# The prologue of a fused embedding, attention and feed-forward kernel: pixels loaded in halves, image 0 embedded alone, up and down weights turned inside image 0's slot

## The chip, the cores and the metric

The kernel runs on one core of a Trainium2 chip. The metric is the time of one execution in device microseconds (us), lower being better. Three runs of the kernel before took 1593.89, 1594.09 and 1595.01 us. Engines are named as in the profile: PE is TensorE, DVE is VectorE, ACT is ScalarE, POOL is GpSimd, SP is SyncE, which issues all loads and stores.

## What is computed

64 images of 3 x 224 x 224 pixels become 196 patches of 768 values each, which are projected to 256 values; a bias and position values are added, and 77 rows of text are appended. One attention layer and one gated feed-forward layer follow, both with a norm ahead and a residual:

```python
def reference(x, txt, W_embed, b_embed, pos_embed, Wq, Wk, Wv, w_gate, w_up, w_down):
    h = patches(x) @ W_embed + b_embed + pos_embed      # 64 x 196 x 256
    h = concatenate([h, txt], axis=1)                   # 64 x 273 x 256
    n = layernorm(h)
    q, k, v = n @ Wq.T, n @ Wk.T, n @ Wv.T
    y = softmax(q @ k.T) @ v + n
    h = h + y / norm(y)
    z = layernorm(h)
    hid = silu(z @ (w_gate / 127).T) * (z @ (w_up / 127).T)   # int32 weights, 768 hidden
    return h + hid @ (w_down / 127).T
```

## The kernel before, in words

Every operand of a product is split into a high part, rounded to the type fp32r by ScalarE, and a low part, the difference, by VectorE. A product is then three products (high by high, low by high, high by low; `mm3`, lines 617 to 619). So nearly every TensorE result goes PSUM, ScalarE copy (`hi_part`, line 1017), VectorE subtraction (`lo_part`, line 1275), and back to TensorE. Wq and Wk are multiplied with each other once, so that attention needs only one projection.

The program of each engine is written out by hand; nothing is scheduled by a tool. The work goes in slots, one for each image. A slot holds the image's attention from the scores on, the feed-forward layer of the image before, and the start of the next image (norm, transposes, projection). Pixels are loaded for pairs of images: 84 partitions (2 images x 3 channels x 14 rows of patches) by 3584 values. ScalarE moves them from `raw` to `pix` in four steps (`move_pixels`), TensorE transposes them in six blocks (`fill`, 28 transposes), and ScalarE and VectorE split them into `patches_T`. A pair's embedding is two products (`embed(0)`, `embed(1)`) of 18 matmuls of 392 columns, for both images at once. Three fills belong to each slot. The slots of images 0, 1 and 2 (`FIRST`, `SECOND`, `EVEN`) and the last ones are written out; between them a loop of four slots runs.

Transposes share two PSUM banks, `tp`. Each use of one has a number (`USE_...`, `Slot.use`), and a use waits until VectorE has split the use before the last one (`tp_split`).

Ahead of the first slot stands the prologue. SyncE loads the first pair's pixels whole, then w_embed, Wq, Wk, Wv, positions, bias, text, w_gate. The second pair's pixels wait for all four pixel moves. w_gate, w_up and w_down, int32, come one after the other into one buffer, `wint`, and VectorE casts each (lines 1437, 1445, 1454) before the next is loaded. TensorE does six fills, `embed(0)` for images 0 and 1, the product of Wq and Wk, Wv's transposes, `embed(1)`, transposes image 0's embedding back, does three fills of the second pair and w_gate's three groups of transposes (4 transposes of 128x128 each), the transposes of image 0's x, its projection, and the six groups of w_up and w_down. Image 0's slot has no feed-forward part. It ends with a flag: VectorE reduces the low parts of the three feed-forward weights (`largest_lo`, line 1428), TensorE transposes the result, and reads a flag; with all low parts zero, which whole numbers give, the rest of the program is a branch with two matmuls to a feed-forward product in place of three.

## Time and profile before

| | before |
|---|---|
| runs | 1593.89, 1594.09, 1595.01 us |
| profiled execution | 1594.42 us |
| its span | 1592.6 us |
| TensorE busy | 1537.0 us, 97% |
| VectorE busy | 1141.5 us, 72% |
| ScalarE busy | 960.6 us, 60% |
| POOL busy | 800.2 us, 50% |
| mean granted TensorE clock | 0.987 |

The span goes from the first to the last instruction of the profiled execution; 1.8 us of its time lie around it. Busy time is what an engine spends in its instructions. The granted clock is the share of TensorE's full speed that the throttle grants. Times in rows are counted from the start of the span.

### The profile page before, as it was taken

The numbers are of one execution on the slowest core, as the hardware profiler recorded it, in microseconds if no ns is written. First come the engines' busy times: TensorE is split into PE (matmuls) and PEld (weight loads), VectorE is DVE, ScalarE is ACT, GpSimd is POOL, SyncE is SP. The second block draws the span as 40 slices with busy tenths as digits, with TensorE's granted clock in tenths as the row PEclk, the third lists the DMA queues.
The fourth block names the chain that finished last, engine by engine and source line by source line (L and its number), as shares of the span: only waits on it lengthen the run. The fifth ranks groups of instructions, "written<-read, shape, count | busy, mean of one in ns | idle before, by whom it ended". The sixth has DMA issues, their size and how long they took to land.

```text
span 1592.6 us, 40257 instructions
## 1 busy us (share of the span) xinstructions
PE 1537.0 (97%) x11985; PEld 1506.5 (95%) x11985; DVE 1141.5 (72%) x3048; ACT 960.6 (60%) x2748; POOL 800.2 (50%) x1573
## 2 busy tenths in 40 slices
PE   4699999999999999999999999999999999999987
PEld 4699999999999999999999999999999999999986
DVE  3677777776767777677777777777676777767674
ACT  3466665675666666566666666567566666656553
POOL 1245545554644654554564554555464465455453
PEclk9799999999999999999999999999999999999998
DMA  6110212110121211112111021212012121111000
GB/s 171 45 42 17 60 48 58 47 52 27 36 61 49 57 46 36 40 41 61 49 49 45 20 58 47 58 45 53 22 41 61 49 57 46 33 43 42 30 19 16
DMA packets 44159, 74.78 MB, mean 47 GB/s; under 512 B 7060, under 2 KB 41176, under 8 KB 41432
## 3 DMA queue, kind: packets, MB, share of 16 engines
q1 hardware_dynamic: 44120, 74.28, 17.7%
q8 instruction: 21, 0.34, 0.1%
q14 instruction: 18, 0.15, 0.0%
HBM read 47.85 MB, written 17.89 MB: 41 GB/s over the span
## 4 chain that ended last, share of the span: by engine, by line
PE 84%; DVE 7%; issue 3%; ACT 3%; POOL 2%; DMA 1%; DVEq 0%; POOLq 0%; ACTq 0%; SPq 0%
PE attention L617 13%; PE attention L618 12%; PE attention L619 12%; PE feed_forward L755 11%; PE feed_forward L756 11%; PE transposing L622 9%; PE feed_forward L787 5%; PE feed_forward L790 5%; PE transposing L641 3%; PE attention L733 1%; DVE x_T L1275 1%; DVE feed_forward_parts L1403 1%; ACT z_norm L1067 1%; ACT patches_T_hi L1017 1%; POOL rstd L478 1%
## 5 line engine op out<-in xcount | busy, mean ns | idle before, releaser
L533 POOL TENSOR_TENSOR hid_T_lo<-feed_forward_parts,hid_T_hi 128x256 fp32r<-128x256 f32 (+1 forms) x384 | 296.5, 780 | 96.5 <-ACT hid_T_hi L1017 91.9
L1403 DVE TENSOR_TENSOR feed_forward_parts<-feed_forward_parts,feed_forward 128x256 f32<-128x256 f32 (+1 forms) x378 | 162.4, 430 | 91.6 <-PE feed_forward L756 79.8
L755 PE MATMUL feed_forward<-z_T_hi,w_up_T_hi 128*128 128x256 f32 (+1 forms) x756 | 220.7, 310 | 0.0
L755 PE MATMUL feed_forward<-z_T_hi,w_gate_T_hi 128*128 128x256 f32 (+1 forms) x756 | 213.8, 301 | 0.0
L1394 DVE SCALAR_TENSOR_TENSOR feed_forward_parts<-feed_forward_parts,feed_forward 128x256 f32<-128x256 f32 (+1 forms) x378 | 163.6, 433 | 66.8 <-ACT feed_forward_parts L1105 63.0
L787 PE MATMUL feed_forward<-w_down_T_hi,hid_T_hi 128*128 128x256 f32 (+1 forms) x846 | 208.0, 286 | 1.7 <-POOL hid_T_lo L533 1.7
L473 POOL TENSOR_TENSOR minus_mean<-mean_var,minus_one 128x2 f32<-128x2 f32 (+1 forms) x128 | 25.1, 196 | 364.6 <-DVE mean_var L1356 319.3
L790 PE MATMUL feed_forward<-w_down_T_hi,hid_T_lo 128*128 128x256 f32 (+1 forms) x846 | 204.8, 282 | 0.0
L756 PE MATMUL feed_forward<-z_T_lo,w_up_T_hi 128*128 128x256 f32 (+1 forms) x756 | 203.8, 288 | 0.0
L756 PE MATMUL feed_forward<-z_T_lo,w_gate_T_hi 128*128 128x256 f32 (+1 forms) x756 | 203.5, 288 | 0.0
L1017 ACT ACTIVATE hid_T_hi<-feed_forward_parts 128x256 fp32r<-128x256 f32 (+1 forms) x384 | 164.5, 428 | 64.5 <-DVE feed_forward_parts L1403 64.4
L1105 ACT ACTIVATE feed_forward_parts<-feed_forward 128x256 f32<-128x256 f32 (+1 forms) x378 | 148.1, 392 | 46.9 <-PE feed_forward L756 42.6
L787 PEld LDWEIGHTS feed_forward<-w_down_T_hi,hid_T_hi 128*128 128x128 f32 (+1 forms) x846 | 156.3, 185 | 2.4 <-POOL hid_T_lo L533 2.3
L790 PEld LDWEIGHTS feed_forward<-w_down_T_hi,hid_T_lo 128*128 128x128 f32 (+1 forms) x846 | 155.9, 184 | 0.0
L1017 ACT ACTIVATE z_T_hi<-transposing 128x256 fp32r<-128x256 f32 (+1 forms) x128 | 44.2, 396 | 178.3 <-PE transposing L622 178.2
L756 PEld LDWEIGHTS feed_forward<-z_T_lo,w_up_T_hi 128*128 128x128 f32 x756 | 143.5, 190 | 0.0
L755 PEld LDWEIGHTS feed_forward<-z_T_hi,w_up_T_hi 128*128 128x128 f32 x756 | 142.8, 189 | 0.5
L756 PEld LDWEIGHTS feed_forward<-z_T_lo,w_gate_T_hi 128*128 128x128 f32 x756 | 142.8, 189 | 0.0
L755 PEld LDWEIGHTS feed_forward<-z_T_hi,w_gate_T_hi 128*128 128x128 f32 x756 | 142.5, 189 | 0.1
L617 PE MATMUL attention<-patches_T_hi,w_embed_hi 128*128 128x392 f32 x384 | 136.8, 356 | 1.2 <-DVE patches_T_lo L1275 1.2
L618 PE MATMUL attention<-patches_T_hi,w_embed_lo 128*128 128x392 f32 x384 | 131.9, 343 | 0.0
L619 PE MATMUL attention<-patches_T_lo,w_embed_hi 128*128 128x392 f32 x384 | 131.2, 342 | 0.0
(183 smaller groups left out, 4859.0 us busy)
## 6 DMA issues: line engine op xcount, KB each, us to landing
raw_pixels<-in_x SPq DMA_DIRECT2D x32, 1176.0 KB
out_h<-result SPq DMA_DIRECT2D x64, 256.0 KB, 2.1
x_rem_stacked<-x_split_rem_hi SPq DMA_DIRECT2D x128, 32.0 KB, 1.9
h<-in_txt SPq DMA_DIRECT2D x64, 60.0 KB, 1.7
x_rem_stacked<-x_split_rem_lo SPq DMA_DIRECT2D x64, 32.0 KB, 2.1
h_rem_next<-in_txt SPq DMA_DIRECT2D x64, 17.0 KB
result<-x_norm_rem_next SPq DMA_DIRECT2D x16, 68.0 KB
h_rem<-h_rem_next SPq DMA_DIRECT2D x16, 68.0 KB
```

Source lines behind the costliest of these rows:

```text
L533: nc.gpsimd.tensor_tensor(hidT[1][:, c, 0:ff_cols], hid[HID(m_par, c)][:, 0:ff_cols], hidT[0][:, c, 0:ff_cols].bitcast(F32), ALU.subtract) ...
L617: nc.tensor.matmul(dst, left[0], right[0], start=start, stop=False)
L618: nc.tensor.matmul(dst, left[1], right[0], start=False, stop=False)
L619: return nc.tensor.matmul(dst, left[0], right[1], start=False, stop=stop)
L755: nc.tensor.matmul(dst, weights[0], right[0], start=start, stop=False)
L756: return nc.tensor.matmul(dst, weights[0], right[1], start=False, stop=stop)
L787: nc.tensor.matmul(dst, hi, wdT[0][:, c, :], start=c == 0, stop=False)
L790: done = nc.tensor.matmul(dst, lo, wdT[0][:, c, :], start=False, stop=c == HC - 1)
L1017: nc.scalar.activation(dst, src, ACT.Copy).then_inc(signal, 1)
L1105: nc.scalar.activation(th[c % 2][:, 0:ff_cols], (bank or fb[(2 * c) % 3])[:, 0:ff_cols], ACT.Tanh, scale=0.5 * INT_SCALE).then_inc(tanh_do ...
L1394: nc.vector.scalar_tensor_tensor(ga[c % 2][:, 0:ff_cols], th[c % 2][:, 0:ff_cols], 1.0, (bank or fb[(2 * c) % 3])[:, 0:ff_cols], ALU.add, ...
L1403: nc.vector.tensor_tensor(hid[HID(m_par, c)][:, 0:ff_cols], ga[c % 2][:, 0:ff_cols], (bank or fb[(2 * c + 1) % 3])[:, 0:ff_cols], ALU.mult ...
```

## The change

The prologue and image 0's slot are written anew; the slots of all other images and the loop are as before.

- The first pair's pixels are loaded in two halves, and w_embed in two. ScalarE and VectorE each move one side of each half (`first_move`).
- The six first fills go to six banks of their own (`FIRST_BANKS`), and the weights' groups (`W_GROUPS`: 1 for query and key, 1 for Wv, 3 each for gate, up, down) go round the three banks `fb`, so `tp` isn't used by either.
- Image 0 is embedded alone, in two products of 18 matmuls of 196 columns into two banks (`embed_one`); image 1's two follow after image 0's embedding has been transposed.
- w_gate and w_up are loaded into two buffers, w_down into the first of these once gate is turned. ScalarE casts w_gate, POOL casts w_up and w_down (`to_float`).
- One of gate's groups stands ahead of, one between and one behind the two projections of image 0. The groups of w_up and w_down, and all six fills of the second pair, are in image 0's slot (`first_slot`), with the three reductions of `largest_lo`. `xn_next` is normalised by ScalarE, not POOL.
- 54 transposes of the identity whose results are not read (`keep_warm`): 20 at the start, 12 between the halves, 14 ahead of the embedding, 8 ahead of x.
- SyncE's copies of image 0's remainder rows (`copy_rem`) wait for all 11 weight groups.

TensorE at the start, before: `transposing` is the pair of shared banks, `w_embed` the embedding's weights.

```order
L614 UNCONDITIONAL_BRANCH
L641 MATMUL transposing<-identity,patch_pixels 128x84 x28
L617 MATMUL attention<-patches_T_hi,w_embed_hi 128x392
L618 MATMUL attention<-patches_T_hi,w_embed_lo 128x392
L619 MATMUL attention<-patches_T_lo,w_embed_hi 128x392
```

TensorE at the same place now:

```order
L643 UNCONDITIONAL_BRANCH
L651 MATMUL attention<-identity 128x128 x20
L651 MATMUL feed_forward<-identity,patch_pixels 128x84 x14
L651 MATMUL attention<-identity 128x128 x12
L651 MATMUL transposing<-identity,patch_pixels 128x84 x10
L651 MATMUL attention<-identity,patch_pixels 128x84 x4
L651 MATMUL attention<-identity 128x128 x14
L646 MATMUL attention<-patches_T_hi,w_embed_hi 128x196
```

The 28 transposes are in five banks and a sixth, with 46 transposes of the identity around them, and the first product has 196 columns in place of 392.

ScalarE from the first embedding to image 0's transposed x, before:

```order
L1051 ACTIVATE embedding_T<-attention 128x392
L1017 ACTIVATE w_qk_hi<-transposing 128x512
L1017 ACTIVATE wv_T_hi<-transposing 128x512
L1044 ACTIVATE patch_pixels<-raw_pixels 84x7x128 x2
L1051 ACTIVATE embedding_T<-attention 128x392
L1017 ACTIVATE patches_T_hi<-transposing 128x84x5 x2
L1017 ACTIVATE patches_T_hi<-transposing 128x84x4
L1017 ACTIVATE w_gate_T_hi<-transposing 128x512 x3
L1036 ACTIVATE x_T_rem<-transposing 128x51
L1038 ACTIVATE x_T<-transposing 128x273
```

ScalarE at the same place now:

```order
L1220 ACTIVATE embedding_T<-attention 128x196 x2
L1118 ACTIVATE w_qk_hi<-feed_forward 128x512
L1220 ACTIVATE embedding_T<-attention 128x196
L1118 ACTIVATE wv_T_hi<-feed_forward 128x512
L1220 ACTIVATE embedding_T<-attention 128x196
L1182 ACTIVATE x_norm_rem_next<-h_rem_next,minus_mean_rstd,rstd 68x256
L1239 ACTIVATE result<-result 128x1536
L1137 ACTIVATE x_T_rem<-transposing 128x51
L1139 ACTIVATE x_T<-transposing 128x273
```

The second pair's pixels and fills and gate's groups are gone from in front of x; the norm of the remainder rows and the cast of w_gate (`result<-result`) are new there.

VectorE at the end of image 0's slot, from the first residual sum (`h_mid`) to the flag, before:

```order
L1336 SCALAR_TENSOR_TENSOR h_mid<-y,one_over_norm,h 128x256 x2
L1275 TENSOR_TENSOR x_T<-transposing,x_T 128x256
L1346 BN_STATS bn<-h_mid 128x6 x2
L1356 BN_AGGR mean_var<-bn 128x2 x2
L1275 TENSOR_TENSOR xw_T_lo<-attention,xw_T_hi 128x273 x2
L1607 TENSOR_REDUCE w_lo_any<-feed_forward 1x1
L1609 TENSOR_SCALAR w_lo_flag<-w_lo_any 1x1
```

VectorE at the same place now, up to the flag's reduction:

```order
L1483 SCALAR_TENSOR_TENSOR h_mid<-y,one_over_norm,h 128x256 x2
L1422 TENSOR_TENSOR patches_T_lo<-transposing,patches_T_hi 128x84x4
L1422 TENSOR_TENSOR w_down_T_lo<-feed_forward,w_down_T_hi 128x512
L1422 TENSOR_TENSOR patches_T_lo<-transposing,patches_T_hi 128x84x5
L1422 TENSOR_TENSOR w_down_T_lo<-feed_forward,w_down_T_hi 128x512
L1422 TENSOR_TENSOR patches_T_lo<-transposing,patches_T_hi 128x84x5
L1422 TENSOR_TENSOR patches_T_lo<-transposing,patches_T_hi 128x84x4
L1584 TENSOR_REDUCE w_lo_max<-w_up_T_lo 128x1
L1584 TENSOR_REDUCE w_lo_max<-w_down_T_lo 128x1
L1652 TENSOR_REDUCE w_lo_any<-w_lo_max 128x1
L1493 BN_STATS bn<-h_mid 128x6 x2
L1503 BN_AGGR mean_var<-bn 128x2 x2
L1655 TENSOR_REDUCE w_lo_any<-feed_forward 1x1
```

Two groups of w_down, four fills of the second pair and two of the reductions have come in front of the statistics; the projection's parts (`xw_T_lo`) have gone ahead of all of it.

The diff, cut to its core:

```diff
+    FIRST_USES = ("h", "probs0", "probs1", "probs2", "x0", "x1", "fill0", "fill1", "fill2", "fill3", "fill4", "fill5")
...
-    USES = {ODD: left(ODD_USES), EVEN: left(EVEN_USES), FIRST: left(EVEN_USES, "z"), SECOND: left(ODD_USES),
+    USES = {ODD: left(ODD_USES), EVEN: left(EVEN_USES), FIRST: left(FIRST_USES), SECOND: left(ODD_USES),
...
+        FIRST_BANKS = (fb[0], fb[1], fb[2], tp[0], tp[1], ab[2])
...
-            sp.dma_start(raw[:, :], x_rows[0:px_rows, :]).then_inc(px_loaded, 16)
-            sp.dma_start(wstage[1][:, :].rearrange("p (c d) -> p c d", d=dim),
-                         w_embed.rearrange("(c p) d -> p c d", p=P)).then_inc(w_loaded[3], 16)
+            for half in range(2):
+                at = slice(half * px_cols // 2, (half + 1) * px_cols // 2)
+                sp.dma_start(raw[:, at], x_rows[0:px_rows, at]).then_inc(first_loaded[half], 16)
+            sp.sem_inc(px_loaded, 16)
+            sp.sem_inc(px_moved, MOVES)
             sp.sem_inc(stored_rem, 16 * QUAD)
+            for part, done in enumerate((w_loaded[3], w_loaded[7])):
+                rows = slice(part * channels * P, (part + 1) * channels * P)
+                sp.dma_start(wstage[1][:, part * channels * dim:(part + 1) * channels * dim]
+                             .rearrange("p (c d) -> p c d", d=dim),
+                             w_embed[rows, :].rearrange("(c p) d -> p c d", p=P)).then_inc(done, 16)
...
-            sp.wait_ge(px_moved, MOVES)
+            sp.dma_start(wstage[0][:, 2 * DC * dim:3 * DC * dim].rearrange("p (c d) -> p c d", c=DC),
+                         wv.rearrange("(c p) d -> p c d", p=P)).then_inc(w_loaded[2], 16)
+            for i, w in enumerate((w_gate, w_up)):
+                if i == 1:
+                    sp.wait_ge(we_split, 2)
+                sp.dma_start(w_ffn[i].bitcast(I32).rearrange("p (c d) -> p c d", d=dim),
+                             w.rearrange("(c p) d -> p c d", p=P)).then_inc(w_loaded[4 + i], 16)
+            for side_ in range(2):
+                sp.wait_ge(first_moved[side_], 2)
             sp.dma_start(raw[:, :], x_rows[px_rows:2 * px_rows, :]).then_inc(px_loaded, 16)
-            sp.wait_ge(w_float, 1)
-            sp.dma_start(wint[:, :].rearrange("p (c d) -> p c d", d=dim),
-                         w_up.rearrange("(c p) d -> p c d", p=P)).then_inc(w_loaded[5], 16)
-            sp.wait_ge(w_float, 2)
-            sp.dma_start(wint[:, :].rearrange("p (c h) -> p c h", h=hidden),
+            sp.wait_ge(w_turned, UP)
...
-                    sp.wait_ge(w_float, 3)
+                    sp.wait_ge(w_turned, W_GROUPS)
...
+            def to_float(i):
+                pool.wait_ge(w_loaded[4 + i], 16)
+                nc.gpsimd.tensor_copy(w_ffn[i], w_ffn[i].bitcast(I32)).then_inc(w_float, 1)
...
+            def keep_warm(bank, times):
+                for _ in range(times):
+                    turn(bank[:, 0:P], ident[:, :], P)
+
+            def w_bank(g):
+                if g >= len(fb):
+                    pe.wait_ge(w_split, g - len(fb) + 1)
+                return fb[g % len(fb)]
...
+            keep_warm(ab[0], 20)
             for j in range(FILLS):
-                fill(j, 0, j, j % 2)
+                if j == FILLS // 2:
+                    keep_warm(ab[0], 12)
+                first_fill(j)
+            keep_warm(ab[0], 14)
+            pe.wait_ge(first_split, FILLS)
             pe.wait_ge(we_split, 1)
-            embed(0, FILLS)
+            for f in range(DC):
+                embed_one(0, f, ab[f])
...
+            pe.wait_ge(consts_set, 1)
+            pe.wait_ge(first_emb_out, DC)
+            transpose_embedding(0, None, USE_H, USE_H % 2)
+            embed_one(1, 0, EMB)
...
+            embed_one(1, 1, EMB)
+            keep_warm(fb[2], 8)
...
-            transpose_weights(1, USE_UP, HC, DC)
-            transpose_weights(2, USE_DOWN, DC, HC)
+            transpose_ffn(GATE)
+            pe.wait_ge(w_split, WQK + 1)
+            project(0, 0, 0, 0, USE_X + DC, None)
+            transpose_ffn(GATE + 1)
+            project(0, 1, 0, 0, USE_X + DC, None)
+            transpose_ffn(GATE + 2)
+            pe.wait_ge(emb_out, DC)
+
+            def first_slot(s):
+                n = s.n
+
+                def fills(j):
+                    fill(j, 1, s.use(f"fill{j}"), s.bank(f"fill{j}"))
+
+                for t in range(T + 1):
+                    scores(n, t)
+                transpose_embedding(1, None, s.use("h"), s.bank("h"))
+                for key in range(T + 1):
+                    transpose_probs(n, key, s.use(f"probs{key}"), s.bank(f"probs{key}"))
+                transpose_ffn(UP)
+                transpose_ffn(UP + 1)
+                for f in range(DC):
+                    weigh(n, s.j, s.quad, f, s.use("probs2") + 1)
+                for f in range(DC):
+                    transpose_x(n + 1, s.m_par, s.next_j, s.next_quad, f, s.use(f"x{f}"), s.bank(f"x{f}"))
+                transpose_ffn(UP + 2)
+                for t in range(T):
+                    attend(n, t)
+                fills(0)
+                fills(1)
+                project(n + 1, 0, s.next_j, s.next_quad, s.use("x1") + 1, None)
+                transpose_ffn(DOWN)
+                project(n + 1, 1, s.next_j, s.next_quad, s.use("x1") + 1, (y_done, T * n + T))
+                fills(2)
+                transpose_ffn(DOWN + 1)
+                fills(3)
+                transpose_ffn(DOWN + 2)
+                fills(4)
+                fills(5)
+                embed(0, s.use("fill5") + 1)
+                pe.wait_ge(w_lo_seen, 4)
+                turn(fb[0][0:1, 0:P], lo_any[:, 0:1], P).then_inc(w_lo_seen, 1)
...
+            for half in range(2):
+                first_move(half)
+                for j in range(half * FILLS // 2, (half + 1) * FILLS // 2):
+                    hi_part(fill_view(patT[0], j), fill_bank(FIRST_BANKS[j], j), first_filled, j + 1, first_hi)
...
+            normalise_x_rem(0, None)
+            act.wait_ge(w_loaded[4], 16)
+            nc.scalar.activation(w_ffn[0], w_ffn[0].bitcast(I32), ACT.Copy).then_inc(w_float, 1)
...
+                move_pixels(1, 0)
+                weights_hi(UP + 2)
+                move_pixels(1, 1)
+                x_part(n + 1, s.m_par, 0)
...
-            nc.vector.tensor_copy(wstage[1][:, :], wint[:, :]).then_inc(w_float, 1)
...
+                weights_lo(UP + 2)
+                for t in range(T):
+                    add_attended(n, s.j, s.par, t)
+                largest_lo(0, wgT, UP)
+                fills(0)
+                fills(1)
+                projection_lo(n + 1, 0)
+                weights_lo(DOWN)
+                projection_lo(n + 1, 1)
+                add_normed(n, s.par, 0)
+                add_normed(n, s.par, 1)
+                fills(2)
+                weights_lo(DOWN + 1)
+                fills(3)
+                weights_lo(DOWN + 2)
+                fills(4)
+                fills(5)
+                largest_lo(1, wuT, DOWN)
+                largest_lo(2, wdT, W_GROUPS)
+                dve.wait_ge(w_lo_seen, 3)
+                nc.vector.tensor_reduce(lo_any[:, 0:1], lo_max[:, :], AX_X, ALU.max).then_inc(w_lo_seen, 1)
```

## Rows read from the trace of the kernel before

**Rows 1.** The page: busy time of TensorE; its granted clock in 40 slices.

```profile
PE 1537.0 (97%) x11985; PEld 1506.5 (95%) x11985; DVE 1141.5 (72%) x3048; ACT 960.6 (60%) x2748; POOL 800.2 (50%) x1573
...
PEclk9799999999999999999999999999999999999998
```

**Rows 2.** Busy time by stage: engine, busy us (x instructions); granted clock, DMA.

```profile
0.00:22.04 22.04, 4.93 (x28) 3.99 (x29) 4.88 (x7) 9.19 (x12) 2.86 (x20) 1.00 0.86 234
22.04:33.07 11.03, 10.44 (x48) 9.86 (x48) 3.78 (x6) 3.76 (x6) 0.00 (x0) 1.00 0.30 84
33.07:44.30 11.23, 7.03 (x37) 5.00 (x37) 7.55 (x19) 4.40 (x10) 3.06 (x7) 0.62 0.18 65
44.30:53.13 8.83, 7.14 (x36) 6.06 (x36) 3.52 (x6) 4.25 (x10) 2.10 (x3) 0.71 0.04 11
53.13:79.75 26.62, 17.67 (x110) 16.16 (x108) 18.02 (x38) 11.05 (x29) 7.43 (x18) 0.82 0.27 63
79.75:1592.60 1512.85, 1489.76 (x11731) 1465.48 (x11731) 1103.76 (x2972) 927.96 (x2682) 784.74 (x1525) 0.99 0.17 44
```

**Rows 3.** Timeline of the start: start us, duration us, engine, line, tiles [idle before].

```profile
9.16 1.79 ACT L1044 ACTIVATE patch_pixels<-raw_pixels 84x896 f32<-84x896 f32 x2 [7.15 <-DMA raw_pixels<-in_x]
...
11.19 1.48 ACT L1017 ACTIVATE w_embed_hi<-feed_forward_parts 128x1536 fp32r<-128x1536 f32 x1 [0.23 <-DMA feed_forward_parts<-in_L_tok_W_embed]
...
14.26 0.98 ACT L1017 ACTIVATE patches_T_hi<-transposing 128x420 fp32r<-128x420 f32 x2
...
15.35 1.75 DVE L1275 TENSOR_TENSOR w_embed_lo<-feed_forward_parts,w_embed_hi 128x1536 fp32r<-128x1536 f32 x1
```

**Rows 4.** Chain of waits, in order of time: start us, us, what.

```profile
25.32 0.33 PE attention L617
...
26.19 0.18 PE attention L618
...
27.09 1.73 PE transposing L838 x8
...
46.72 0.23 PE attention L617
...
53.65 0.13 PE attention L619
...
75.39 4.36 issue
```

**Rows 5.** Timeline, from w_gate's cast to the x transposes.

```profile
22.65 0.96 DVE L1437 CAST feed_forward_parts<-result 128x1536 f32<-128x1536 int32 x1 [0.76 <-DMA result<-in_L_ffn_w_gate]
...
38.05 1.11 POOL L488 TENSOR_SCALAR x_norm<-h,rstd,minus_mean_rstd 128x256 f32<-128x256 f32 x2 [0.23 <-POOL minus_mean_rstd L482]
...
41.23 0.66 PE L622 MATMUL transposing<-identity,x_norm 128*128 128x128 f32 x2 [0.33 <-DVE w_gate_T_lo L1275]
```

**Rows 6.** Timeline, a w_up pair of groups on ScalarE and VectorE.

```profile
48.66 1.09 ACT L1017 ACTIVATE w_up_T_hi<-transposing 128x512 fp32r<-128x512 f32 x2
...
49.27 1.29 DVE L1275 TENSOR_TENSOR w_up_T_lo<-transposing,w_up_T_hi 128x512 fp32r<-128x512 f32 x2 [0.95 <-ACT w_up_T_hi L1017]
```

**Rows 7.** Timeline of SyncE: the load of text for image 1.

```profile
52.32 0.59 SPq L343 DMA_DIRECT2D h<-in_txt  x1
```

**Rows 8.** POOL's operations by form, whole run: xcount | busy us, mean ns.

```profile
L488 POOL TENSOR_SCALAR x_norm<-h,rstd,minus_mean_rstd 128x256 f32<-128x256 f32 x128 | 71.2, 561 | 13.6 <-POOL minus_mean_rstd L482 13.6
...
L512 POOL CAST x_T<-x_T_rem 128x68 fp32r<-128x68 f32 x48 | 11.7, 243 | 0.2 <-issue 0.2
...
L454 POOL MEMSET probs<- 128x1056 f32 x1 | 1.0, 983 | 0.0
```

**Rows 9.** Timeline of VectorE at the end of image 0's slot.

```profile
65.11 1.74 DVE L1428 TENSOR_REDUCE w_lo_max<-w_down_T_lo 128x1 f32<-128x1536 f32 x1
...
68.25 0.50 DVE L1275 TENSOR_TENSOR patches_T_lo<-transposing,patches_T_hi 128x336 fp32r<-128x336 f32 x1
...
71.30 0.74 DVE L1346 BATCH_NORM_STATS2 bn<-h_mid 128x6 f32<-128x256 f32 x2
```

More of the change, by code:

```diff
@@ L542, in _ @@
             x_rem_lo(0)
+            to_float(1)
             def odd_slot(s):
@@ L596, in even_slot @@
                 low(2)
+                if s.kind == FIRST:
+                    to_float(2)
                 gather_u_rem(n, s.j)
@@ new lines, in first_fill @@
+            def first_fill(j):
+                lo, hi = FILL[j % 3]
+                half = j // 3
+                if lo < grid // 2:
+                    pe.wait_ge(first_moved[0], half + 1)
+                if hi > grid // 2:
+                    pe.wait_ge(first_moved[1], half + 1)
+                for g in range(lo, hi):
+                    done = turn(FIRST_BANKS[j][:, (g - lo) * px_rows:(g - lo + 1) * px_rows],
+                                pix[:, g, half * HALF:(half + 1) * HALF], px_rows)
+                done.then_inc(first_filled, 1)
@@ L1080, in normalise_x_rem @@
             def normalise_x_rem(n, uses_before):
-                act.wait_ge(transposed, uses_before)
+                if uses_before is not None:
+                    act.wait_ge(transposed, uses_before)
                 act.wait_ge(shifted[0], n + 1)
```

296 lines of the change are left out of this document (171 added, 125 removed).

## The prediction, on record before the changed kernel ran

> **What bounds the kernel now.** I read the page first. TensorE is busy for 1537.0 us, 97% of the span, and the reader sees one exception in the slices: the first two of forty, where the granted clock falls too [rows 1]. The program around them, the loop over images, is not edited. So everything the change can give or cost lies before the second image's slot, and whatever it saves there moves all later work forward by the same amount, because TensorE then goes on without a gap.
>
> The table by stage [rows 2] cuts this start at the points I compare: first product of the embedding (22.04 us), transposes of image 0's embedding (33.07), first projection (44.30), first scores (53.13), first scores of the second slot (79.75). TensorE is busy 4.93 of the first 22.04 us, and 17.67 of the 26.62 us of image 0's slot. Nothing there is bound by one engine. Each stage is a chain of load, ScalarE copy, VectorE subtraction and a TensorE step that waits for both.
>
> **First products of the embedding, 22.04 to 14.2.** Before, ScalarE starts on the pixels at 9.16, all of them loaded by then, and does w_embed_hi (1.48) between the copies; VectorE's w_embed_lo (1.75) stands ahead of the second patch block, and the transposes wait for it in turn, since they share two banks [rows 3]. Now the first half of the pixels is loaded alone. Its bytes are half, so it should land near 6 us and its copies and three fills are over when the second half lands. That one can't be later than 9.2 by the same row unless the new split itself costs. From there: copy 0.9 (half of 1.79), first transposes 0.6, three ScalarE parts of the fills (0.98 for two before, with 0.05 more each for the hand-over: 1.6), half of w_embed_hi 0.8, half of w_embed_lo 0.9, hand-over 0.2: 14.2. Own banks mean that no transposing waits for a subtraction. The dummies are in TensorE's queue ahead of real work: 12 before the second half's fills (a window of about 1.2 us) and 14 before the embedding (2.2 us). At 0.1 each they fit; at 0.2 each they make the start up to 1.8 us late. Ends: 13.4 and 16.0.
>
> **Image 0 alone, 11.03 to 5.9.** A product of 392 columns takes 0.33 us at 25.32 and 0.18 at 26.19 [rows 4]: the array's two levels, 1.2 and 2.4 GHz, though the granted clock reads 1.00 for both. 274 columns take 0.13 at the fast level and 0.23 at the slow one. 196 columns must lie between 0.09 (half of 0.18) and 0.13; I take 0.11. 36 products are 4.0 us, the query-key product 1.73, waiting for the second half of w_embed 0.2: transposes of the embedding at 20.1. At the slow level 36 x 0.165 = 5.9, so the ends are 5.1 and 7.8. Image 1's 36 products and Wv's group run afterwards, while POOL and VectorE work on image 0's norm, so they cost nothing as long as they and the 8 dummies (0.6 + 4.0 + 0.5 + 0.9) fit in the 6.1 us of the next term. They just do.
>
> By the Trainium skill ("TensorE: Matmul & The Clock Gate", What's actually happening), the array is at half clock after idleness and at full clock after sustained work of any kind. The trace agrees: 1.00 granted in the stretch full of products, 0.62 in the sparse one behind it [rows 2]. By that page the 20 dummies, which start as soon as the identity exists, would have the array fast before the first pixel; the sum would be about 2.5 us lower, a rival below.
>
> **Embedding transposed to first projection, 11.23 to 9.0.** POOL ends x_norm at 38.05 + 1.11 = 39.16, 6.1 after 33.07 [rows 5]. Before, the x transposes wait for gate's groups and start at 41.23. Now they start at once: 6.1 + 2.9 for two transposes with their two splits. ScalarE's cast of w_gate (as w_embed_hi, 1.5) comes just before x_T_hi; it starts about 5.3 after the transposes and ends at 6.8, when the first block is there, so I leave 0.1 for it. The load of w_gate, issued about 1 us later than before, is ahead of the second pair of pixels in the queue, so earlier than at 22.65, where w_gate's cast of before waited for it [rows 5]. Ends 8.5 and 10.
>
> **Projection to scores, 8.83 to 3.9.** Removed from here: three groups of w_up and three of w_down, with their ScalarE parts of 0.55 and subtractions of 0.65 [rows 6]. Left: 12 products at 0.13 to 0.23 (1.6 to 2.8), one gate group between them (0.55), last split 1.0. Ends 3.3 and 4.6.
>
> **Image 0's slot, 26.62 to 34.3.** Added: six weight groups, three fills, two pixel copies. ScalarE: 6 x 0.55 + 3 x 0.55 + 2 x 0.9 = 6.8. VectorE: 6 x 0.65 + 3 x 0.58 = 5.6. Since TensorE, ScalarE and VectorE hand work round in this slot, I take the larger sum, plus 0.9 for two waits. One is text for image 1: it is issued 8.0 after the first projection (52.32 against 44.30) [rows 7], so near 37, and VectorE reads it sooner after the scores than before; perhaps 0.5 late. The other is POOL's cast of w_up, in front of the copy of image 0's exponentials. The nearest rows are a cast of 68 elements in 0.243 us, a scaling of 256 in 0.561 and a memset of 1056 in 0.983 [rows 8]. By elements that is 5.5, 3.4 and 1.4 us for 1536. I take 3.4, the middle one and nearest in work; up to 3.5 is hidden beside the scores. The second cast comes after x_norm of image 1 and has 6 us before the norm needs POOL. In a sentence of its own: the Trainium skill ("GPSIMD Engine Reference", Elementwise — side-by-side cycle accounting) gives 1.8 cycles an element for one input, an estimate of 2.3 us; with it the slot is 0.3 shorter.
>
> The end of the slot changes form but not length. Before, the last fill's subtraction is at 68.75 and the branch's flag is read at 75.39. Now two reductions over w_lo (1.74 each) stand between the last fill and the flag [rows 9]: 3.5 + 0.2 + statistics 1.1 + flag 0.5 = 5.3, beside the embedding's 18 products, 3.3 at the fast level or 5.9 at the slow one. The 4.36 of the branch [rows 4] stays. Ends of the slot: +5.6 (VectorE's sum alone) and +10.5 (ScalarE's sum, slow clock, late cast).
>
> **Sum.** 14.2 + 5.9 + 9.0 + 3.9 + 34.3 = 67.3 instead of 79.75: 12.4 us less. The profiled execution took 1594.42 (span 1592.6 and 1.8 around it), 0.3 over the median of 1594.09. 1594.4 - 12.4 = 1582.0. All good ends together give -17, all bad ones -4.
>
> **Rivals.** (1) Fast array throughout: 36 products at 0.09, fills at 0.5, no slow products in the slot's embedding. 1579.5. For it: 20 dummies are 2 to 4 us of unbroken work. Against: 1 us of idleness after them and sparse fills. (2) Slow array throughout: the slot now has more short transposes between waits. 36 x 0.055 for image 0, 1.8 for late dummies, 1.2 in projection, then 18 scores x 0.10 and the slot's embedding 18 x 0.15, less what I have already counted: +6.5, 1588.5. For it: before, the clock fell in such a stretch, to 0.62 on average. (3) No change: the second slot is held by another event, the third pair's pixels or z. Its pixel load now stands behind a wait for all weight groups, but is read only after hidden blocks of that slot; z needs POOL for 3 us while the branch takes 4.4. 1594. (4) Slower: POOL's int32 casts. Both are ahead of small POOL steps that TensorE waits for. Each us beyond 3.5 for the first and beyond 6 for the second is lost, so 12.4 us are gone when a cast takes 11 us; at 13 us the time is 1598. Against it: it would be 8.5 ns an element, against 3.6 in the dearest row.
>
> **Chances.** Forecast 0.60, rival 1 0.15, rival 2 0.16, rival 3 0.04, rival 4 0.05. The range 1577.5 to 1588.5 takes in both clocks and most of the ends. A measurement here can tell 0.2% (3.2 us) from no change. Faster by more than that 0.92, within it 0.03, slower 0.05.
>
> **What would show it.** In the changed profile: pixels copied near 6 and 9.2 us; first 196-column product near 14.2; its spacing 0.09 to 0.13; embedding transposed near 20; first projection near 29; first scores near 33; POOL casts of 128x1536 near 3.4 us; second slot's scores near 67; beyond that every image as before. I am wrong if the halves land later than 9.2, if dummies hold up fills, if a POOL cast is over 6 us, or if the slot takes over 38 us.

## The result and the profile after

| | before | changed |
|---|---|---|
| median of the runs | 1594.55 us (1593.89 to 1595.43, 4 runs) | 1578.34 us (1577.55 to 1579.70, 4 runs) |
| ratio, 95% interval | | 0.9899 [0.9882, 0.9916] |
| span of the profiled execution | 1592.6 us | 1575.6 us |
| mean granted TensorE clock | 0.987 | 0.995 |

The changed kernel is 1.0% faster. The forecast was 1582.0 us, 3.7 us above the median, within the range. Where the time went is read with the same cuts as [rows 2], taken at the same events. First the page, TensorE's busy time and granted clock, and the POOL and ScalarE lines beside them:

```profile
PE 1535.7 (97%) x12075; PEld 1506.2 (96%) x12075; DVE 1139.0 (72%) x3048; ACT 958.3 (61%) x2751; POOL 799.3 (51%) x1574
...
PEclk9999999999999999999999999999999999999999
```

There are 90 matmuls more: 54 dummies, and 36 because the first pair takes four products of 18 matmuls of 196 columns in place of two of 392. TensorE's busy time still fell by 1.3 us. Then the stage table of the changed kernel (length, busy time and count of PE, PEld, DVE, ACT and POOL, granted clock, DMA share, GB/s):

```profile
0.00:13.94 13.94, 10.03 (x75) 9.05 (x75) 5.51 (x10) 7.33 (x11) 2.85 (x20) 1.00 0.87 245
13.94:19.89 5.95, 5.95 (x44) 5.64 (x45) 1.39 (x3) 0.67 (x2) 0.00 (x0) 1.00 0.98 285
19.89:28.98 9.09, 7.56 (x63) 6.72 (x62) 4.52 (x15) 5.07 (x11) 2.51 (x6) 1.00 0.44 102
28.98:32.27 3.29, 2.64 (x20) 2.43 (x21) 1.97 (x4) 2.05 (x6) 0.27 (x1) 1.00 0.00 0
32.27:64.20 31.93, 20.84 (x144) 18.54 (x144) 22.04 (x46) 16.57 (x40) 12.08 (x23) 0.95 0.32 80
64.20:1575.60 1511.40, 1488.69 (x11731) 1463.85 (x11731) 1103.58 (x2972) 926.65 (x2682) 781.63 (x1525) 1.00 0.17 44
```

Beside [rows 2]: 22.04, 11.03, 11.23, 8.83 and 26.62 became 13.94, 5.95, 9.09, 3.29 and 31.93. The second image's slot starts at 64.20 instead of 79.75, 15.55 us earlier. The rest, with the same 11731 matmuls, is 1.45 shorter. Together that is the 17.0 us between the spans.

The start and image 0's slot in the changed kernel, from its timeline (start us, duration us, engine, line, tiles, idle time before), answer [rows 3]:

```profile
6.11 0.95 ACT L1216 ACTIVATE patch_pixels<-raw_pixels 84x896 f32<-84x896 f32 x1 [4.09 <-DMA raw_pixels<-in_x]
...
8.94 0.96 ACT L1216 ACTIVATE patch_pixels<-raw_pixels 84x896 f32<-84x896 f32 x1
...
11.96 1.57 ACT L1118 ACTIVATE w_embed_hi<-feed_forward_parts 128x768 fp32r<-128x768 f32 x2
12.83 1.83 DVE L1422 TENSOR_TENSOR w_embed_lo<-feed_forward_parts,w_embed_hi 128x768 fp32r<-128x768 f32 x2
...
34.07 1.46 POOL L520 CAST feed_forward_parts<-feed_forward_parts 128x1536 f32<-128x1536 int32 x1
...
38.12 0.43 DVE L1493 BATCH_NORM_STATS2 bn<-h 128x6 f32<-128x256 f32 x1 [0.67 <-DMA h<-in_txt]
...
53.79 1.74 DVE L1584 TENSOR_REDUCE w_lo_max<-w_up_T_lo 128x1 f32<-128x1536 f32 x1
55.45 1.74 DVE L1584 TENSOR_REDUCE w_lo_max<-w_down_T_lo 128x1 f32<-128x1536 f32 x1
```

The first half of the pixels is copied from 6.11, three microseconds ahead of 9.16 in [rows 3]. The second copy, at 8.94, waits for nothing: its half has landed while ScalarE did its parts of the first fills. The cast of w_up on POOL, 3.4 us in the forecast, takes 1.46 and ends before the copy of the exponentials needs POOL at 36.05.

The chain of waits (start us, us, what) answers [rows 4]:

```profile
14.27 0.11 PE attention L647
...
18.31 1.75 PE feed_forward L911 x8
...
25.20 0.33 ACT embedding_T L1220
...
26.02 1.37 ACT result L1239
...
54.53 0.33 PE attention L647
...
59.56 4.64 issue
```

Products of 196 columns are spaced 0.11 us. ScalarE's cast of w_gate (`result`) stands in the chain before x_T_hi, as reckoned, and ahead of it ScalarE's copy of image 1's embedding, at 25.20. At the end of the slot 392 columns again go at 0.33, the array's slow level, and the branch is 4.64 long (4.36 before).

### The profile page after: what moved, and what is told of

The parts are those of the page before. It is cut to its first block, busy times and chain, and to the rows that moved or that the text cites. A ratio compares the mean times of both kernels' runs of the same rounds, so it can differ in the third digit from the quotient of the medians.

```text
span 1575.6 us, 40362 instructions
## 1 busy us (share of the span) xinstructions
PE 1535.7 (97%) x12075; PEld 1506.2 (96%) x12075; DVE 1139.0 (72%) x3048; ACT 958.3 (61%) x2751; POOL 799.3 (51%) x1574
## 4 chain that ended last, share of the span: by engine, by line
PE 85%; DVE 5%; ACT 5%; issue 3%; POOL 0%; DMA 0%; DVEq 0%; SPq 0%; ACTq 0%; POOLq 0%
PE attention L646 13%; PE attention L647 13%; PE attention L648 12%; PE feed_forward L824 11%; PE feed_forward L825 10%; PE transposing L651 8%; PE feed_forward L856 6%; PE feed_forward L859 6%; PE transposing L707 3%; ACT z_norm L1165 2%; ACT patches_T_hi L1118 1%; PE attention L802 1%; DVE y L1468 1%; DVE x_T L1422 1%; DVE feed_forward_parts L1550 1%
## 5 line engine op out<-in xcount | busy, mean ns | idle before, releaser
L646 PE MATMUL attention<-patches_T_hi,w_embed_hi 128*128 128x392 f32 (+1 forms) x396 | 139.4, 352 | 2.1 <-DVE patches_T_lo L1422 1.1
L647 PE MATMUL attention<-patches_T_hi,w_embed_lo 128*128 128x392 f32 (+1 forms) x396 | 134.4, 339 | 0.0
L648 PE MATMUL attention<-patches_T_lo,w_embed_hi 128*128 128x392 f32 (+1 forms) x396 | 133.7, 338 | 0.0
```

Source lines behind the costliest of these rows:

```text
L646: nc.tensor.matmul(dst, left[0], right[0], start=start, stop=False)
L647: nc.tensor.matmul(dst, left[1], right[0], start=False, stop=False)
L648: return nc.tensor.matmul(dst, left[0], right[1], start=False, stop=stop)
```

## The experiments

The runs are called e1 to e11 below. Stages are given in the order of the table above: start, embedding, to projection, to scores, slot of image 0. The slot's successor is "second slot". Each ratio is to the kernel before, run on the same chip.

**The changed kernel again**, beside several of the variants: 1579.91 us, 0.9905 [0.9888, 0.9921]; stages 15.01, 5.96, 9.09, 3.30, 31.62. So the same program starts its products at 13.94 or at 15.01, and a difference of about 1 us in the first stage of one execution tells nothing. Its rest is 1512.72 against 1511.40, and the windows of the last stretch show why (the changed kernel's first execution, then the second; last three columns are granted clock, DMA share, GB/s):

```profile
1540.00:1575.60 35.60, 24.14 (x158) 21.46 (x157) 16.84 (x39) 10.38 (x29) 12.40 (x19) 0.92 0.05 18
```

```profile
1540.00:1577.70 37.70, 26.55 (x163) 24.29 (x162) 17.15 (x39) 11.02 (x30) 12.44 (x19) 0.82 0.05 17
```

The tail's granted clock differs from one execution to the next, and 1.3 us with it. The rest of the kernel before took 1512.85 [rows 2], within 0.2 of the second execution, so nothing shows that the 1.45 us by which the rest is shorter in the first one are a gain of the change.

**e1.** **Without the dummies.**

```diff
             def keep_warm(bank, times):
-                for _ in range(times):
+                for _ in range(0):
```

> The changed kernel with all 54 transposes of the identity left out, nothing else. Theory A (the clock: the changed kernel was faster than I forecast because the array stayed at its fast level from before the first pixel to 54 us, where the kernel before spent about 14 us at the slow one): the 36 products of image 0 run at 0.165 in place of 0.111 at first, part of the later stages goes slow, the first scores come 2 to 4 us later and the time is near 1581.5 to 1584. Rival B (the order alone: own banks and free engines shorten the chains, the clock is a side effect): the chain is made of ScalarE and VectorE steps, the first scores come less than 1 us later and the time stays within 1 us of 1578.3.

Measured: 1641.89 us, 1.0291 [1.0274, 1.0308]; stages 15.06, 8.39, 9.08, 3.30, 32.00. The products of image 0 are spaced 0.21, which costs 2.4 us. But the kernel is 63.6 us slower than the changed one, and the time is lost where nothing was edited. The rest, from the windows:

```profile
67.83:1637.70 1569.87, 1505.89 (x11731) 1474.76 (x11731) 1104.96 (x2972) 927.28 (x2682) 781.55 (x1525) 0.99 0.17 43
```

The waits of TensorE between 300 and 1500 us in this kernel (engine, line, waited for, us in total, times, longest):

```profile
PE attention L646 <- issue: 21.7, 12, 2.0
PE attention L648 <- issue: 15.5, 12, 1.9
```

Its DMA queue of instruction fetches (packets, MB, share):

```profile
q8 instruction: 138, 2.26, 0.6%
```

The same queue between 300 and 1400 us alone, in the middle of the loop:

```profile
q8 instruction: 100, 1.64, 0.6%
```

In that stretch the changed kernel has no packet on this queue at all, and its waits list no issue. Its whole run has:

```profile
q8 instruction: 21, 0.34, 0.1%
```

In each pass of the loop, four images long, TensorE stands still at each of the two lines for up to 2 us, with no other engine to wait for, and instructions are fetched anew in every pass, 117 packets more in all. A pass takes 98 to 101 us instead of 94.6. The two waits, 37.2 us together, are the larger part of the some 53 us that the stretch from 300 to 1500 us lost at that pace (an estimate: 12.1 passes, each 4.35 us longer). TensorE's products also take longer there, 128.0 ns of busy time each on average against 126.3 in the changed kernel. 1.92 MB in 117 packets is 16.4 KB each. The Trainium skill ("Advanced Engine Details and Errata", ISA Cache) gives instruction lines of 16 KB, 256 instructions each. The packets' size agrees. Two readings were left: the loop is hurt by where it lies in TensorE's program, 54 transposes earlier, or by something the dummies did for the array.

**e10.** **Without the dummies, their place kept.** 54 transposes stand at the head of the general branch, which isn't taken here, ahead of the loop.

```diff
             def pipeline(general):
+                if general:
+                    for _ in range(54):
+                        turn(ab[0][:, 0:P], ident[:, :], P)
```

> The changed kernel without its dummy transposes, as in e1_no_dummies, but with 54 transposes put into the general branch of the program, which is not executed, ahead of the steady loop, so that TensorE's program has as many instructions before its loop as with the dummies. Leaves out nothing of the computation. Theory (the loss of e1 was the place of the loop in TensorE's program, and not a colder array): the loop takes 94.6 us for four images as in the changed kernel, the instruction-fetch queue moves about 21 packets and not 138, and only the 2.4 us stay that the embedding of image 0 lost in e1 (8.4 instead of 5.95): about 1581 to 1583 us. Rival (without the dummies something else holds the loop back): 98 to 101 us for four images and about 1640 us again. A middle result, 1590 to 1630, would say that the instructions ahead of the branch matter and not their number.

Measured: 1583.96 us, 0.9924 [0.9904, 0.9945]; 21 packets of instruction fetches, none between 300 and 1400 us; a pass 94.6 us. The 58 us that e1 lost behind the second slot's start (1569.87 against 1511.40) were the place. Nothing that the 54 did at run time is left in this kernel, and the loop is whole again. Stages 15.55, 8.66, 9.09, 4.99, 32.74, from the windows:

```profile
15.55:24.21 8.66, 8.66 (x45) 8.40 (x45) 1.38 (x3) 0.67 (x2) 0.00 (x0) 1.00 0.80 215
...
33.30:38.29 4.99, 4.78 (x20) 4.41 (x21) 2.27 (x4) 2.24 (x7) 0.24 (x1) 0.50 0.00 0
```

What the dummies give is 2.4 (e1) to 2.7 us in the embedding. The 1.7 us that this execution lost from projection to scores, where the granted clock was 0.50, can't be put down to them: e1, without dummies, took 3.30 there at 1.00, and e7 below, with all of them, 4.82 at 0.65. At the start they bring nothing sure: without them the first product comes at 15.06 (e1) and 15.55 (here), with them and pixels in halves between 13.71 and 16.19 in eight executions. The second slot is 3.6 (e1) to 6.8 us (here) later. The ratios 0.9924 and 0.9899 differ by 4 us, with intervals that overlap.

**e2.** **Pixels in one load.**

```diff
-            for half in range(2):
-                at = slice(half * px_cols // 2, (half + 1) * px_cols // 2)
-                sp.dma_start(raw[:, at], x_rows[0:px_rows, at]).then_inc(first_loaded[half], 16)
+            sp.dma_start(raw[:, :], x_rows[0:px_rows, :]).then_inc(first_loaded[0], 16)
```

> The changed kernel with the first pair's pixels loaded by one transfer again; both engines still move and split them half by half. The first copy then starts near 9.1 us in place of 6.1, and three parts and a copy more follow it: by the sum of steps (copy 0.95, transposes 0.6, three parts 1.35) the second half's copy starts near 12.0 in place of 9.1, so everything is 2.9 us later, about 1581.2. Theory A adds that the array falls slow in the longer idle stretch after the 20 dummies, another 0.5 to 1. Rival: the second half of the pixels, not the first, set the pace, and the time moves by under 1 us.

Measured: 1585.40 us, 0.9939 [0.9922, 0.9955]; stages 19.21, 5.96, 9.09, 3.30, 32.33.

```profile
9.29 0.95 ACT L1214 ACTIVATE patch_pixels<-raw_pixels 84x896 f32<-84x896 f32 x1 [7.28 <-DMA raw_pixels<-in_x]
11.29 1.72 ACT L1116 ACTIVATE patches_T_hi<-feed_forward 128x420 fp32r<-128x420 f32 x3 [1.05 <-PE feed_forward L649]
```

The copy starts 3.2 us later, the first product 5.3 later: 3.2 are the load, the other 2.1 are TensorE's. Its first 14 transposes took 2.22 against 1.23, and the 12 dummies behind them are at 0.23 each, the lateness that the prediction gave for dummies at the slow level. Executions with halves can be as slow: 2.22 in the changed kernel's second one, and in those of e4 and e9, further down, the 12 dummies are at 0.23 too and the first product comes at 16.18 and 16.19. Against these two the single load costs 3.0. But here TensorE had been idle for 4.24 us (about 1 us with halves), and in the first stage of this execution the granted clock falls, as it does in none with halves (last three columns again granted clock, DMA share, GB/s):

```profile
11.00:13.00 2.00, 2.00 (x15) 2.00 (x15) 1.00 (x2) 1.57 (x4) 0.00 (x0) 0.50 0.97 311
```

So the halves are worth 3.0 to 3.2 us by themselves, and up to 5.3 where the later load leaves the array slow. The ratios of four executions (0.9939 against 0.9899 and 0.9905) differ by 5.4 to 6.4 us, nearer the upper figure.

**e3.** **Both images embedded together**, 392 columns, as before.

```diff
-            for f in range(DC):
-                embed_one(0, f, ab[f])
+            for f in range(DC):
+                embed_pair(f, ab[f])
```

> The changed kernel with image 0 and 1 embedded together, two products of 18 matmuls of 392 columns into two banks, both ahead of image 0's transposes. 36 products at 0.18 in place of 0.111 are 2.5 us more ahead of image 0's norm; image 1's own two products no longer follow. So 2.5 us later from the transposed embedding on, near 1580.8. Rival: image 1's products were on the path themselves (TensorE reached x only 0.1 us after POOL's norm), and taking them away gives back 1 us or more: near 1579.5.

Measured: 1582.13 us, 0.9921 [0.9904, 0.9937]; stages 13.96, 8.24, 8.72, 4.51, 31.76. The embedding costs 2.3 more, the next stage 0.4 less, and the second slot starts 3.0 later. 1.2 of that is the array: the projection starts at the slow level (0.23 a product, granted clock 0.70 in the stage). TensorE had stood idle for 4.2 us ahead of x, as image 1's products are gone from the wait for the norm. That this idle time made it slow is not shown, since e7, which has those products, is as slow there (0.65). So the separate embedding is worth 1.8 us, and 3.0 if filling the hole is what keeps the array fast.

**e4.** **w_up and w_down ahead of the slot**, as before.

```diff
-            transpose_ffn(GATE + 2)
+            for g in range(GATE + 2, W_GROUPS):
+                transpose_ffn(g)
...
-                transpose_ffn(UP)
```

(and so for the other five groups, on the three engines)

> The changed kernel with the six groups of up and down weights turned ahead of image 0's scores again, not in its slot. If the groups in the slot were hidden, the whole of their chain (three banks, each group 0.6 on ScalarE and 0.7 on VectorE, w_down loaded only after gate is turned and cast by POOL: load 4.5, cast 1.5) comes on top: first scores 6 to 9 us later, slot shorter by 2 or less: 1583 to 1586. Rival, my forecast's term (the groups cost the slot their full ScalarE time, 3.3 us): the slot gets 3.3 us shorter, and the net is 1581 to 1583.

Measured: 1585.54 us, 0.9934 [0.9917, 0.9951]; stages 16.18, 5.96, 9.10, 11.28, 29.02. The six groups cost 8.0 us before the scores and 2.9 inside the slot: moving them is worth 5.1. The start was 2.2 late in this execution, with its transposes slow.

**e5.** **The dummies alone, in the kernel before** (20, 12, 14 and 8).

```diff
             pe.wait_ge(ident_set, 2)
+            keep_warm(ab[0], 20)
...
+                if j == FILLS // 2:
+                    keep_warm(ab[0], 12)
...
+            keep_warm(ab[0], 14)
             pe.wait_ge(we_split, 1)
```

> The kernel before with the dummies alone: 20 transposes of the identity as soon as it is made, 12 between the halves of the first fills, 14 ahead of the embedding, 8 ahead of x. Theory A: the first embedding's first 11 products take 0.18 in place of 0.33 (1.6 us), and part of the stretch after 36 us is fast: 2 to 3.5 us gained, 1591 to 1592.5, if the dummies between fills, which stand behind waits here, don't delay. Rival B (order alone): the dummies stand behind waits for banks and delay what follows: no gain, 1594 or more.

Measured: 1592.86 us, 0.9986 [0.9976, 0.9995]; stages 22.60, 9.45, 10.78, 7.55, 27.09. They save 1.6, 0.5 and 1.3 us in the three middle stages and cost 0.6 at the start and 0.5 in the slot. The second slot is 2.3 us earlier, and the ratio, from ten executions, says the same: a small gain, at most 0.24%. Its loop passes took 94.6 us.

**e6.** **w_gate's cast on VectorE instead of ScalarE.**

```diff
-            act.wait_ge(w_loaded[4], 16)
-            nc.scalar.activation(w_ffn[0], w_ffn[0].bitcast(I32), ACT.Copy).then_inc(w_float, 1)
...
+            dve.wait_ge(w_loaded[4], 16)
+            nc.vector.tensor_copy(w_ffn[0], w_ffn[0].bitcast(I32)).then_inc(w_float, 1)
```

> The changed kernel with w_gate's cast on VectorE, after Wv's low part, where VectorE is idle for 3.5 us, in place of ScalarE, where it ends at 27.40 and the copy of x, whose transposes are ready near 26.9, comes behind it. If ScalarE's cast is on the path: 0.4 to 0.5 us sooner from the first projection on, and all later: 1577.9. If something else is late there (the low parts of x): no change. Not to be told apart by time alone, but by the start of the first projection (28.98).

Measured: 1578.29 us, 0.9897 [0.9881, 0.9914]; the stage to the projection takes 8.94 instead of 9.09. That is not the price of ScalarE's cast, for the cast on VectorE (24.26) holds up another engine. A step of POOL's norm beside it takes 0.80 us here and 0.19 in the changed kernel:

```profile
24.26 0.95 DVE L1603 CAST result<-result 128x1536 f32<-128x1536 int32 x1
...
24.46 0.80 POOL L509 TENSOR_TENSOR minus_mean_rstd<-minus_mean,rstd 128x3 f32<-128x3 f32 x1
```

x is normalised 0.6 us later for it, and the chain goes through POOL and no longer through ScalarE. 0.15 is what is left of the two.

**e7.** **The text of image 1 loaded earlier.**

```diff
+            load_text(1, 1)
             sp.wait_ge(w_turned, UP)
```

> The changed kernel with image 1's text loaded in the prologue, behind the second pair's pixels, in place of behind the copies of image 0's remainder rows. VectorE's wait of 0.67 us at 38.12 goes. The chain after it is probabilities, weighing, attended values, so up to 0.67 us sooner for the second slot: 1577.7. Rival: the last part of the slot is bound by the transposed fills, and it comes back as idle time: no change at the second slot.

Measured: 1580.10 us, 0.9908 [0.9891, 0.9924]; stages 13.71, 5.96, 9.09, 4.82, 31.79. The slot is 0.14 shorter than 31.93 and 0.17 longer than the second execution's 31.62. So the wait of 0.67 us for the text, on VectorE in the rows above, cost at most 0.14, though the chain of waits led through it. The scores came 1.5 late with a granted clock of 0.65 in that stage.

**e8.** **Dummies at the end of the slot** (10, 4 and 9 around the last two fills).

```diff
+                pe.wait_ge(w_split, DOWN + 1)
+                keep_warm(fb[2], 10)
                 fills(4)
+                keep_warm(fb[2], 4)
                 fills(5)
+                keep_warm(fb[2], 9)
```

> The changed kernel with 23 more dummies in image 0's slot, between the last transposes and ahead of its embedding. In the changed kernel 11 or so of these 18 products run at 0.33 and the embedding ends at 58.8, after VectorE's statistics (58.44). Theory A: all at 0.18, the embedding ends near 57.3, the flag then hangs on VectorE's statistics at 58.4: 0.3 to 0.5 us gained, 1577.9. Rival: the dummies stand in front of real fills and cost more than they bring, or change nothing, since VectorE is the later one.

Measured: 1578.84 us, 0.9898 [0.9882, 0.9915]; slot 31.30, 0.6 or 0.3 shorter than in the two executions without. The slow products are gone, and the chain shows what is late instead (`w_lo_max` are the reductions over the low parts):

```profile
54.79 3.33 DVE w_lo_max L1588 x2
...
59.70 4.78 issue
```

VectorE's two reductions end nearly as late as the slow products did, and hide part of what the dummies win. The other half, reductions gone and products slow, was not run.

**e9.** **Both ends of the tail**: these dummies, the reduction over w_down's low part on ScalarE (a square with a sum), the flag's transpose between the products, and the two edits before.

```diff
-                largest_lo(2, wdT, W_GROUPS)
...
+                act.wait_ge(w_split, W_GROUPS)
+                nc.scalar.activation(w_ffn[1], flat(wdT)[1].bitcast(F32), ACT.Square,
+                                     accum_out=lo_max[:, 2:3]).then_inc(w_lo_seen, 1)
```

> The changed kernel with the three edits before (w_gate cast on VectorE, image 1's text early, dummies in the slot) and a shorter way to the flag: the low parts of w_down are tested by ScalarE (squares with their sum) beside VectorE's test of w_up, and the transpose for the flag stands ahead of the last six products of the slot's embedding. Theory: 0.5 from the cast, 0.6 from the text, and the flag ready when the embedding ends, near 57.3 in place of 59.6 in the changed kernel: 2 to 3.5 us in all, 1575 to 1576.5. Rival: the edits overlap, since the end of the slot waits for the chain of fills alone; 1 us or less.

Measured: 1576.31 us, 0.9876 [0.9859, 0.9892]; stages 16.19, 5.96, 8.93, 3.29, 29.63.

```profile
34.37:64.00 29.63, 21.82 (x168) 19.31 (x168) 20.17 (x45) 18.05 (x42) 12.08 (x23) 0.96 0.33 85
```

The slot is 2.0 to 2.3 us shorter, and the median is the lowest of all. Four of the five edits act in the slot; how much is due to which of them isn't shown, only that the dummies alone gave 0.3 to 0.6. Against the changed kernel on the same chip (0.9905 [0.9888, 0.9921]) the intervals just overlap; the slot's rows, not the medians, carry this.

**e11.** **The kernel before with 21 dummies in its slot**, around the transposes of the probabilities.

```diff
                 if s.kind == FIRST:
+                    keep_warm(fb[2], 3)
                 transpose_probs(n, 0, s.use("probs0"), s.bank("probs0"))
                 gates(1)
+                    keep_warm(fb[2], 12)
...
+                    keep_warm(fb[2], 6)
```

> The kernel before with 21 dummy transposes (3, 12 and 6) in image 0's attention, around the transposes of its probabilities, where its array ran at the slow level from 57.6 us for 6.8 us of the span; nothing is left out. Theory (that slow stretch is what made the slot of before cost more than I reckoned for the changed kernel, whose weighing and attending ran at 0.13 and not at 0.23 us a product): the stretch from the first scores to those of the next slot comes down from 26.6 to about 24.2 us, and the whole from about 1594.6 to 1592 us. Rival (the slot is paced by ScalarE and VectorE, and the slow products stand beside them): the slot stays within 0.5 of 26.6 and the time within 0.2% of the kernel before, or somewhat above it, by the 21 transposes. If the number of instructions ahead of the loop matters, the loop of four images would be over 94.6 us; then the slot alone is to be read.

Measured: 1629.52 us, 1.0209 [1.0179, 1.0240]. Instruction fetches are 138 packets again and the passes take 96 to 98 us, so only the slot is to be read: 26.61, against 26.62. The weighing's 14 products now go at 0.13 and not at 0.23, and nothing is gained. The chain of the kernel before says why:

```profile
56.15 1.66 DVE w_lo_max L1428
...
60.52 1.75 DVE w_lo_max L1428
```

While those products run (60.74 to 64.08) VectorE has a reduction of 1.75 us and the statistics behind it, which set the end. In the chain of this run both reductions stand again, with 1.66 and 1.75. My theory for the slot's miss, a slow array in the slot of before, falls.

## Why the prediction came out as it did

- **What bounds it.** Right: all but 1.45 us of the difference lies before the second slot, and that rest varies by 1.3 between two executions of one program.
- **First products, 14.2.** 13.94 in one execution, 15.01 in another; the ends were 13.4 and 16.0. The halves land near 6 and before 8.94. The lateness given for dummies at the slow level is real, and a little larger than the bad end allowed: 16.18 and 16.19 in the executions of e4 and e9.
- **Image 0 alone, 5.9.** 5.95; 0.11 a product, 1.75 for the query-key product. Image 1's products and the 8 dummies fit but for 0.1: POOL's x_norm ends at 25.92, they end at 26.04, and the x transposes start at 26.17. They are not free on ScalarE, though: the copy of image 1's embedding, at 25.20, puts the cast of w_gate off.
- **To projection, 9.0.** 9.09, and partly luck. The cast was to end 6.8 after the transposes of the embedding and ended 7.5 after them (27.40), for the copy and the norm of the remainder rows stood ahead of it. What follows, both splits of x, took 1.6.
- **To scores, 3.9.** 3.29. The 12 products went at 0.13, the good end; executions with the granted clock at 0.5 to 0.65 there took 4.8 to 5.0, past the bad end of 4.6. Which of the two comes is not settled by the code, so 0.6 us of the miss is luck.
- **Slot, 34.3.** 31.93: the step that was mis-sized, 2.4 us of the 3.1 by which the sum (67.3 against 64.20) was off. Three parts of it are seen. ScalarE's busy time grew by 5.52 (16.57 - 11.05), not 6.8: its added instructions overlap at their ends, and I summed them apart. The waits of 0.9 hardly counted: e7 shows 0.14 at most for the text, and POOL's cast ended before anything needed POOL. And I left the rest of the slot as it was, while two reductions (1.66 and 1.75) stood in the chain of before; of those on VectorE in the changed slot, at 45.73, 53.79 and 55.45, the first lies beside work of ScalarE and the last two beside slow products. That the reductions' moving gave back time is read from the two chains; no run moves them alone. So that the slot grew by 5.31, near ScalarE's 5.52, doesn't show that ScalarE paces it; by e4 the six groups are 2.9 of it, where the sum had 3.3.
- **The sum.** -12.4 forecast, -15.55 measured. Span: -17.0.
- **Rivals.** The time is nearest the first one's (1579.5), but not by its mechanism: 196 columns are at 0.11 and not 0.09, the fills' first five transposes take 0.59, and the slot's embedding did start at the slow level, 0.33 a product. The second needed a slow array throughout; e10's execution comes near it from projection to scores only. The third (another event holds the second slot) did not come: it starts 15.55 earlier. The fourth needed casts of 11 us; 1.46 and 1.47 were measured.
- **The array before the first pixels.** Its 14 transposes took 1.23 us after an idle time of 1.06, the fast level, in one execution; in the second execution of the same program they took 2.22 after an idle time of 1.01, and 2.22 again in e2, after 4.24. Of the eight executions with dummies and halves, four were at 1.23 or 1.24 and four at 2.22. By the Trainium skill ("TensorE: Matmul & The Clock Gate", What's actually happening) the 20 dummies would have the array fast before the first pixel. The first execution agrees, the second does not: the dummies alone don't settle the level there, and what does is not shown here. The 2.5 us that the prediction hung on it did not come at the start, which was 13.94 against 14.2.
- **POOL's cast.** 1.46 us, not 3.4. From the best case in the Trainium skill ("GPSIMD Engine Reference", Elementwise — side-by-side cycle accounting), 1.8 cycles an element, comes an estimate of 2.3 us. The measurement is below it, and it decides.
- **Not foreseen:** that the place of the loop in TensorE's program has a price of its own. None of the rivals held it. That the count of instructions ahead of the loop fell on the good side was luck and not reasoning: the same kernel without its dummies is 46 us slower than the kernel before (e1).

Read together, the parts of the 15.55 us by their own runs: halves 3.0 to 5.3 (e2), image 0 embedded alone 1.8 to 3.0 (e3), the six groups 5.1 (e4), dummies 2.4 to 2.7 (e1 and e10, the embedding alone). That is 12.3 to 16.1, with no proof that they simply add. The banks of their own for the first fills were not tried apart.

## What to carry to other kernels

Where a start is a chain of stages, forecast it stage by stage from events that both kernels have, and for the stage that receives work take the chain's items out one by one before adding an engine's sum: what moves off the chain counts as much as what comes on. When two things end a stage nearly together (slow products and reductions here), an experiment on one shows little while the other stays. When work is moved to an idle engine, look at what the others do in that moment: a cast on VectorE made a small step of POOL four times as long. And after any edit that adds or drops instructions ahead of a loop, look at the packets of the instruction queue before believing a time: 54 transposes taken away cost 58 us through their place alone.

## What was not expected of the hardware

- TensorE's loop runs at 94.6 us a pass or at 96 to 101, by how many instructions stand ahead of it. With 11985, 12039, 12075 and 12098 matmuls in all it was 94.6 and 20 to 22 packets; with 12006 and 12021 it was slow and 138 packets; with 12021 and 54 more ahead of the loop, never executed, 94.6 and 21. In the fast programs no instruction is fetched in the middle of the loop, in the slow ones the fetches go on in every pass (100 packets in e1, 104 in e11, between 300 and 1400 us). Why these counts and not the others is open.
- A POOL cast of 128x1536 int32 to float took 1.46 us, 0.95 ns an element, against 243 ns for 68 elements and 561 ns for a scaling of 256 in [rows 8].
- The granted clock reads 1.00 in the embedding of e1 (0.21 a product) and of the changed kernel (0.11) alike: early in a program a column at 1.00 doesn't show the level, the spacing of the products does. A column at 0.50 does go with the slow level, in e2 from 11 to 15 us and in e10 from projection to scores, at 0.23 a product of 274 columns.
- A cast of 128x1536 on VectorE (0.95 us) and a POOL step on 128x3 begun 0.2 us later: the POOL step took 0.80 us in place of 0.19 (e6), and 0.80 in e9, which has the same edit.
- The loss to a slow stretch is not fixed to a place: the stage from projection to scores took 3.3 us in most executions and 4.5 to 5.0 in three (e3, e7, e10), with the code alike there.
